# New slot tables for a software-pipelined two-attention and expert kernel on one core

## The edit

No instruction is added, removed or resized, and no semaphore is changed. Only the tables differ: which slot each piece stands in, and with it the order of each engine's stream. All functions that read the tables are as before.

```diff
--- before.py
+++ after.py
@@ -81,87 +81,85 @@
 
     UNITS = {
         X: {
-            0: [("v2", -2, 1), ("rows2", -2, 0)],
-            3: [("next", -4, 1)],
+            1: [("rows2", -2, 0)],
             9: [("turn_n", -3, 0)],
             11: [("mix", -3, 0)],
-            13: [("turn_n", -3, 1)],
-            14: [("up", -3, 0)],
-            15: [("v1", 0, 0), ("q2", -1, 0), ("rows2", -2, 1)],
-            18: [("up", -3, 1)],
-            20: [("k2", -1, 0), ("mix", -3, 1)],
-            21: [("q2", -1, 1), ("up", -3, 2)],
-            22: [("up", -3, 3), ("k2", -1, 1)],
-            27: [("up", -3, 4)],
-            30: [("up", -3, 5)],
-            33: [("up", -3, 6)],
-            34: [("v1", 0, 1)],
-            37: [("up", -3, 7)],
-            38: [("rows1", 0, 0)],
+            12: [("next", -4, 1), ("turn_n", -3, 1), ("up", -3, 0)],
+            15: [("up", -3, 1)],
+            17: [("mix", -3, 1)],
+            18: [("rows2", -2, 1)],
+            20: [("q2", -1, 0), ("k2", -1, 0), ("q2", -1, 1)],
+            21: [("up", -3, 2), ("k2", -1, 1)],
+            22: [("up", -3, 3)],
+            23: [("up", -3, 4), ("up", -3, 5)],
+            24: [("v1", 0, 0)],
+            25: [("up", -3, 6)],
+            34: [("rows1", 0, 0)],
+            38: [("up", -3, 7)],
         },
         Y: {
-            6: [("mdct", 2, 0)],
-            9: [("turn", 1, 0)],
-            10: [("turn", 1, 1)],
-            14: [("q1", 1, 0)],
-            15: [("wo2", -2, 0)],
-            16: [("wo2", -2, 1)],
-            20: [("q1", 1, 1)],
-            21: [("mdct", 2, 1)],
-            22: [("k1", 1, 0)],
-            23: [("k1", 1, 1)],
-            26: [("down", -3, 0), ("v2", -1, 0)],
-            31: [("down", -3, 1)],
-            36: [("rows1", 0, 1)],
-            37: [("next", -3, 0)],
+            2: [("v1", 0, 1)],
+            5: [("mdct", 2, 0)],
+            7: [("turn", 1, 0), ("turn", 1, 1)],
+            10: [("q1", 1, 0)],
+            12: [("wo2", -2, 0)],
+            14: [("wo2", -2, 1)],
+            19: [("down", -3, 0), ("q1", 1, 1)],
+            20: [("k1", 1, 0)],
+            23: [("down", -3, 1)],
+            24: [("mdct", 2, 1)],
+            25: [("k1", 1, 1)],
+            27: [("rows1", 0, 1)],
+            32: [("v2", -1, 0)],
+            34: [("next", -3, 0)],
+            37: [("v2", -1, 1)],
         },
     }
 
 
     S_AT = (
-        (2, 6, 6, 8, 8, 11, 11, 14, 15, 20, 20, 21, 22, 22, 24, 29, 29, 32, 34, 39),
-        (0, 1, 3, 5, 8, 8, 11, 11, 18, 18, 22, 22, 23, 24, 26, 27, 29, 34, 34, 40),
+        (1, 4, 6, 7, 9, 11, 11, 13, 15, 17, 20, 20, 22, 24, 25, 25, 29, 33, 36, 37),
+        (0, 0, 1, 5, 5, 7, 9, 13, 15, 19, 20, 21, 24, 26, 26, 28, 29, 34, 35, 41),
     )
 
     T_AT = (
-        (4, 4, 4, 6, 7, 8, 10, 10, 12, 16, 18, 20, 22, 24, 24, 26, 28, 29, 31, 32, 37, 37, 37, 38, 39),
-        (3, 4, 10, 11, 11, 14, 15, 16, 18, 19, 19, 23, 24, 24, 26, 30, 32, 32, 34, 37, 42, 42, 42, 42, 44),
+        (6, 6, 7, 7, 7, 8, 8, 10, 10, 13, 13, 18, 20, 24, 24, 25, 28, 29, 29, 34, 37, 39, 39, 39, 39),
+        (2, 7, 9, 9, 10, 11, 17, 17, 17, 17, 20, 29, 30, 34, 34, 35, 35, 36, 39, 39, 41, 42, 42, 44, 44),
     )
 
-    M_AT = (9, 13, 16, 23, 23, 23, 31, 36, 36, 38, 40, 40, 40, 48, 48)
+    M_AT = (7, 12, 18, 21, 26, 32, 32, 34, 34, 38, 41, 43, 44, 45, 49)
 
     V_AT = (
-        (15, 15, 21, 21, 21, 24, 34, 34, 34, 34, 39, 39, 39, 41, 42),
-        (22, 25, 25, 32, 32, 34, 34, 40, 40, 42, 46, 46, 48, 51, 51),
+        (18, 18, 18, 20, 20, 29, 32, 32, 34, 34, 40, 40, 40, 40, 40),
+        (23, 26, 26, 36, 36, 39, 39, 40, 40, 45, 46, 46, 47, 47, 51),
     )
 
     O_AT = (
-        (22, 35, 42),
-        (32, 43, 54),
+        (26, 36, 43),
+        (37, 46, 57),
     )
 
     I_AT = (
-        (25, 33, 34, 34, 46),
-        (32, 45, 49, 51, 52),
+        (32, 34, 39, 40, 49),
+        (41, 45, 56, 57, 58),
     )
 
     D_AT = (
-        (33, 35, 48),
-        (47, 51, 58),
+        (34, 42, 49),
+        (54, 57, 59),
     )
 
     JOBS = {
         X: {
             12: [("limits2", -2, 1)],
-            30: [("limits1", 0, 0)],
-            39: [("limits1", 0, 1)],
+            26: [("limits1", 0, 0)],
+            37: [("limits1", 0, 1)],
         },
         Y: {
             0: [("gelus", -3, 0)],
-            20: [("stats_hh", -2, 0)],
-            29: [("limits2", -1, 0)],
-            31: [("stats_h2", -2, 0)],
-            37: [("stats_h", 2, 0)],
+            16: [("stats_hh", -2, 0)],
+            29: [("limits2", -1, 0), ("stats_h2", -2, 0)],
+            36: [("stats_h", 2, 0)],
         },
     }
 
```

## The program it belongs to

```python
h = mdct(x)                                # (32, 626, 128): frames of 256, hop 128, windowed, times a table
h = h + attn(layernorm(h))
h = h + ffn(layernorm(h))

def attn(x):                               # 4 heads of 32
    Q1, K1, V1 = heads(x, Wq1, bq1), heads(x, Wk1, bk1), heads(x, Wv1, bv1)
    s = Q1 @ K1.T / sqrt(32)               # 626 x 626 for each head
    s = where(s >= fifth_largest_of_row(s), s, -inf)
    local = merge(softmax(s) @ V1) @ Wo1.T + bo1
    Q2, K2, V2 = heads(local, Wq2, bq2), heads(local, Wk2, bk2), heads(local, Wv2, bv2)
    glob = merge(softmax(Q2 @ K2.T / sqrt(32)) @ V2) @ Wo2.T + bo2
    return layernorm(x + glob) * gamma + beta

def ffn(x):
    xa = (layernorm(x) * ln_g + ln_b) @ attn_w.T + attn_b + x
    h = gelu(xa @ fc1_w[e].T + fc1_b[e])   # e: one expert for each run of tokens
    y = h @ fc2_w[e].T + fc2_b[e]
    return gelu(y @ next_w.T + next_b)
```

## The kernel as it stood

| | |
|---|---|
| time, median of 3 runs | 2711.98 us (2710.95 to 2712.45) |
| profiled execution: its own time, and its span | 2709.97 us, 2708.2 us |
| PE busy (matmuls) | 2534.9 us, 94% |
| PEld busy (weight loads) | 1909.3 us, 71% |
| DVE busy | 2106.2 us, 78% |
| ACT busy | 1621.3 us, 60% |
| POOL busy | 1186.5 us, 44% |
| mean DMA rate | 83 GB/s |

### One profiled run, no edit

How to read it: one execution, slowest core, us unless ns; L and a number is a source line. 1 busy time by engine, 2 the same in 40 slices (tenths; PEclk the granted TensorE clock), 3 DMA queues, 4 the chain that set the end, 5 groups by cost and what they waited for, 6 DMA issues and landing times.

```text
span 2708.2 us, 68538 instructions
## 1 busy us (share of the span) xinstructions
PE 2534.9 (94%) x26322; PEld 1909.3 (71%) x26322; DVE 2106.2 (78%) x3794; ACT 1621.3 (60%) x3134; POOL 1186.5 (44%) x2059
## 2 busy tenths in 40 slices
PE   5799999999999999999999999999999999999985
PEld 4466777777777777777777777777777777777663
DVE  3688888888888888888888888888888888887630
ACT  1355666665666665666666566666656666765643
POOL 3114443455543445554344555434455534444433
PEclk6899999999999999999999999999999999999987
DMA  3323343333334334333323423432342343333121
GB/s 85 73 72 76 78 102 85 78 93 93 82 83 102 77 76 103 85 82 91 94 76 86 102 75 83 99 93 74 88 102 74 83 102 86 77 93 76 41 53 32
DMA packets 111154, 223.90 MB, mean 83 GB/s; under 512 B 18832, under 2 KB 38864, under 8 KB 110800
## 3 DMA queue, kind: packets, MB, share of 16 engines
q1 hardware_dynamic: 110832, 219.53, 33.0%
HBM read 49.22 MB, written 31.23 MB: 30 GB/s over the span
## 4 chain that ended last, share of the span: by engine, by line
PE 71%; DVE 13%; ACT 6%; issue 4%; POOL 4%; SPq 1%; DMA 1%; POOLq 0%; DVEq 0%; ACTq 0%
PE ring L610 15%; PE product L630 12%; PE product L634 10%; PE scores L594 6%; PE ring L697 5%; DVE prob L877 5%; PE ring L701 5%; PE scores L595 5%; DVE most L830 4%; PE ring L672 3%; PE ring L680 3%; POOL hh L1013 2%; DVE stat L906 1%; DVE parts L917 1%; PE ring L690 1%
## 5 line engine op out<-in xcount | busy, mean ns | idle before, releaser
L739 ACT ACTIVATE prob<-ring 128x512 f32<-128x512 f32 (+3 forms) x1600 | 868.8, 590 | 415.9 <-PE ring L610 373.2
L827 DVE MAX8 top<-scores 128x8 f32<-128x626 f32 (+1 forms) x640 | 495.1, 803 | 196.2 <-PE scores L595 191.1
L830 DVE TENSOR_REDUCE most<-scores 128x1 f32<-128x626 f32 (+1 forms) x640 | 490.1, 799 | 125.3 <-PE scores L595 120.4
L630 PE MATMUL product<-prob,val 128*32 128x256 f32 (+1 forms) x7680 | 528.3, 347 | 2.9 <-DVE prob L877 2.4
L634 PE MATMUL product<-prob,ones 128*32 128x256 f32 (+1 forms) x7680 | 516.1, 340 | 0.0
L877 DVE SCALAR_TENSOR_TENSOR prob<-prob 128x1024 f32<-128x1024 f32 (+3 forms) x480 | 476.8, 1026 | 19.1 <-ACT prob L739 19.1
L1049 POOL TENSOR_TENSOR gz<-gz,h_old 128x640 f32<-128x640 f32 x32 | 49.3, 1541 | 851.4 <-ACT gz L770 851.4
L889 DVE RECIPROCAL stage<-stage 128x128 f32<-128x128 f32 (+1 forms) x320 | 290.8, 918 | 120.3 <-ACT stage L749 120.2
L634 PEld LDWEIGHTS product<-prob,ones 128*32 128x32 f32 (+1 forms) x7680 | 239.6, 110 | 110.7 <-issue 0.9
L630 PEld LDWEIGHTS product<-prob,val 128*32 128x32 f32 (+1 forms) x7680 | 195.6, 109 | 154.4 <-issue 24.1
L749 ACT COPY stage<-product 128x512 f32<-128x512 f32 (+1 forms) x192 | 97.3, 507 | 262.9 <-PE product L634 262.9
(11 more groups left out here) (140 smaller groups left out, 5025.9 us busy)
## 6 DMA issues: line engine op xcount, KB each, us to landing
stack1a<-parts SPq DMA_DIRECT2D x192, 156.5 KB, 3.7
stack1b<-parts SPq DMA_DIRECT2D x192, 156.5 KB, 3.7
stack2a<-parts SPq DMA_DIRECT2D x192, 156.5 KB, 3.7
stack2b<-parts SPq DMA_DIRECT2D x192, 156.5 KB, 3.6
spill<-hx SPq DMA_DIRECT2D x32, 640.0 KB, 5.9
hxp<-spill SPq DMA_DIRECT2D x32, 640.0 KB, 4.7
expert<-experts SPq DMA_DIRECT2D x32, 514.5 KB, 3.5
h_old<-h SPq DMA_DIRECT2D x32, 320.0 KB, 3.6
```

What stands on the lines that cost most here:

```text
L630: pe.matmul(product[h * DK:(h + 1) * DK, 0, 0:n_c], val[a][0:m, j, h * DK:(h + 1) * DK], weights[:, h, :], start=(j == 0), stop=False)
L739: act.activation(prob[0:m, plan.place_in(phase, b, BLOCKS, RING), heads[0]:heads[-1] + 1, 0:n_c], ring[0:m, n % BANKS, 0:len(heads) * n_c] ...
L827: dve.max(top[0:m, k, :], src).then_inc(scores_free, 1)
L830: dve.tensor_reduce(most[0:m, k:k + 1], src, AX.X, ALU.max, negate=True).then_inc(scores_free, 1)
```

## Forecast, written ahead of the run

The prediction took the order of TensorE's stream, with its waits for ring banks, to bound the kernel. It summed 2712 - 24 - 5 - 10 + 22 to about 2695 us, range 2668 to 2722.

## Timing with the edit

Change in run time: +0.79%.

The kernel with the new tables takes 2733.2 us (median of 4 runs, 2725.7 to 2739.0) against 2711.5 us of before in the same comparison: ratio 1.0079, 95% interval 1.0050 to 1.0108. It is slower. The runs also lie further apart than those of before, 13 us against 2 us. The profiled execution, whose trace is read here, is the fastest of the four (2725.7 us, span 2723.7; mean granted clock 0.968). The two slowest runs, 2737.1 and 2739.0 us, show 0.963.

A forecast was written before the change was run, and what follows sets the result against it.

The forecast's parts named there:

- The first step: On TensorE, turned tiles wait less behind q and k units, about 24 us gained, and behind wo2 copies, some 5 us.
- Two fewer runs of value blocks: In TensorE's stream, value blocks stand in 14 runs per batch instead of 16, saving about 10 us.
- four turned tiles in one slot: In slots Y17 and X39, the fourth tile waits 0.3 to 0.5 us in a three-bank ring, costing about 22 us.
- The step that failed: No engine's work moves; the change can only win back TensorE idle time, at most 30.3 us in 1000, or switching cost.
- The strongest other way: VectorE, held by masks in Y32 and Y34, delays score tiles and bunches: about 2737 us; slower by over 0.2% got 0.22.

## Afterwards

### Why the prediction was wrong

The prediction was 2695 us, faster, on the ground that TensorE's order bounds the kernel and that the new tables remove waits from it. The kernel took 2733.2 us against 2711.5. The main cause: moving the second mdct unit from slot Y21 to Y24 made SyncE's in-order stream late. SyncE waits for that unit before it loads the next samples, and the output, the copy of h2 and the stack of the next batch's first attention (its Q and K as the score tiles read them) stand behind that wait. Counted from the addition on POOL that makes hh, once in each iteration, the load went out at 9.7 us instead of 2.1, and all these transfers then left in one heap. With that unit alone put back, the same new tables took 2687.1 us; with the tables left as they are and only the load and its wait moved behind the stack in SyncE's stream, 2674.5 us. The stack itself was issued only 0.7 us later than in the kernel with the unit put back, but it had landed whole 2.3 us later (medians 25.7 and 23.4 us after hh), and the copy of h2 4.1 us later (15.9 and 11.8): the heap counts for more in the stack's delay than the wait. The same edit of SyncE's stream with the old tables gave 2714.1 us, so it is the meeting of the new tables with that load and its wait that costs 59 us.

- The first step held and was sized low: turned tiles would wait less behind q and k units (24 us gained) and behind the copy of wo2 (5 us). Both waits, 15.3 and 7.0 us in 1000, are gone, which over the 2400 us that are steady is 54 us.
- Two fewer runs of value blocks were to give 10 us, and four turned tiles in one slot to cost 22. Together with the waits this was a net gain of 17 us. With SyncE's load moved behind the stack, the tables gained 36 us (2710.9 to 2674.5). The penalty was sized too high: turned tiles wait for exponentials only 2.6 us in 1000 there, which is about 6 us over the steady 2400, where I had charged 22. New waits for limit rows, 4.4 us in 1000, took a part of the gain back. The price of a run was not measured by itself.
- The step that failed is that the change could only win back idle time or the price of switching, with TensorE's order, the ring banks and VectorE as all that could cost. I read the slots as places in the streams of the compute engines and left out SyncE, whose stream has no slots but waits for units that have. The sum had no term for a transfer that comes late. In the new kernel POOL waited 44.8 us in 1000 for the copy of h2, where it had no wait for that copy before, VectorE 27.8 for that h2, value blocks 6.5 for masks, and TensorE 5.0 for the stack.
- The strongest other way that I named was VectorE held by masks ahead of the turned tiles that feed them, 2737 us. The time came out near it by chance. That hold is real but small: VectorE waits for exponentials 8.0 us in 1000 in the kernel after, against 2.5 before, where I had put 1 us for an iteration, some 13 in 1000. It waits just as long, 8.0, in the kernel of 2674.5 us, so it is not what made the change slower.
- A second step was missing, the granted clock. It had stood at 1.00 from 190 to 2450 us, and I took it as given. In one iteration of the new kernel, 29 us after its hh addition, TensorE had done value blocks with pauses (2.49 and 1.83 busy of 3.00 us) and stood 1.1 us before the late stack; the clock then fell to 0.50 for 6.8 us, and so it did in six of 26 iterations, each time after a wait for the stack of 0.6 to 1.9 us. Comparing with the kernel that has the mdct unit put back gives the shares over 26 steady iterations of the two traces: at full clock 79.75 against 78.67 us, 26 x 1.08 is 28 us; and six iterations took 82.86 instead of 79.75, 6 x 3.11 is 19 us, of clock and of the longer wait in just these iterations. Of the 28 us TensorE's listed waits explain about half: they are 19.7 against 12.5 us in 1000. The sum, 47 us, is near the 46 between the medians, but the two traced executions differ by only 37.5 us (2725.7 and 2688.2): the new kernel's trace reaches its first steady iteration 7.4 us sooner, and its end takes 1.6 us less. The Trainium skill, page "TensorE: Matmul & The Clock Gate", section "HAM oscillation — how this bites in real kernels", tells of a kernel where a wait for a transfer between groups of matmuls re-throttles the engine; this case's runs agree: when the wait for the stack was made longer, 1.7 to 3.7 us, by taking two value blocks from in front of it, 25 of 26 steady iterations met half clock and the kernel took 2806.3 us.

That a semaphore wait holds back whatever is issued behind it is what the timeline of the new kernel shows: once the mdct unit is done, the load of the next samples is issued at 1262.87 us, the output at 1263.33, the copy of h2 at 1264.28 and the first part of the stack at 1264.94. The Trainium skill, page "DMA: Bandwidth & Descriptors", section "Anatomy of one DMA — SWDGE (gpsimd) path", says that the wait happens on the issuing sequencer before dispatch and not in the DMA engines; the trace agrees for SyncE's transfers, as SyncE's own queue waited 336.1 us in 1000 for the mdct unit, against 196.1 before.

What stays open: why one pause is followed by a fall of the clock and another is not. The kernel before paused TensorE for 1.07 to 1.09 us in each of 27 iterations, behind a k1 unit, and kept its clock:

```profile
1340.12 0.47 PE L610 MATMUL ring<-stack1a 104*128 104x256 f32 x2 [1.07 <-DVE parts L917]
```

In the new kernel a wait of 0.62 us for the stack was followed by a fall and one of 0.81 us was not, and in the kernel of 2674.5 us a fall followed a wait of 0.57 us. A difference that the traces show is the value blocks: two in a row stood ahead of the pause in the kernel before, four in the new one. The four without the pause kept the clock, and a longer pause with two of them taken away lost it; four against two before the same pause was not run. Only the stretch as a whole was varied, not its parts. Two half measures did not split the loss between h2 and the stack. With the first score tile moved three slots back the kernel took 2729.1 us, since TensorE then waited for the limit row sent behind the stack. With the statistics of h2 moved four slots back it took 2763.1 us, since TensorE reached the late stack sooner and lost its clock in 23 of 26 steady iterations.

### What to carry to other kernels

When a table of slots is changed, list for every unit who else waits for it, transfers above all: a queue that is filled in order hands one late wait on to everything behind it, and the heap that then leaves at once lands later than its parts would (here the median transfer of a stack took 5.0 us instead of 3.9). If a load only needs a buffer to be free and is not urgent, put its wait behind the urgent transfers. On a TensorE that is nearly full, see what stands around each new pause and look at the granted clock of every iteration, not only at the sum of the waits: here iterations in which the clock fell after a wait of 0.6 to 1.9 us took 3.1 us more than the others.

### What the runs showed of the hardware

- The clock falls did not come in each iteration. In the kernel with the new tables they stood at 398, 480, 801, 1282, 1764 and 2245 us; the last four are 481 us apart, which is six iterations. This also fits its wider spread, 2725.7 to 2739.0 us with mean clocks from 0.969 down to 0.963. Waits for the stack of 1.1 us and more, five in all, were each followed by a fall.
- TensorE's busy time rose from 969.70 to 977.01 us in 1000 while it did 1% fewer matmuls. At half clock eight value matmuls of 256 columns took 1.08 us, against 0.61 to 0.64 at the full clock. The two half-clock stretches in these 1000 us account for at most 7 us of busy time; at the old kernel's time for a matmul (969.70 us for 10,327) the new one would show 17 us less, and what makes up the rest is not shown. The count of matmuls in a fixed stretch, with the time per iteration, was the honest measure.
- Removing a wait made the kernel slower, 2733.2 to 2763.1 us: with the statistics of h2 four slots later the waits for masks went, TensorE came to the late stack sooner and stood there 15.4 us in 1000 instead of 5.0, and 23 of 26 iterations met half clock instead of 6.
